# Scatter of an edge network: three of seven groups per block as bf16 products of the message's three parts

## The diff under test

In groups 0, 2 and 4 of each block the message, in fp32, is used as three bf16 parts. The first part is the upper half of each fp32 word, read with a stride of two bf16 elements. VectorE subtracts it from the message into one of two new buffers (`left_e`); the upper half of that is the second part. GpSimd subtracts once more, into a buffer of `hot_e`, and the upper half of that is the third. TensorE multiplies the three parts, as the stationary operand, with the bf16 one-hots straight from the loaded tile. The other four groups are as before. `hot_e` has six buffers instead of eight, and the load of the one-hots into `hot_in` waits for TensorE's scatter (`act_summed`) instead of GpSimd's conversion (`dst_hot`).

```diff
--- before.py
+++ after.py
@@ -43,6 +43,8 @@
 ARENA = 35200
 NA = 9
 NH = 8
+NE = 6
+SPLIT = (0, 2, 4)
 
 SLOTS = 128
 SB = NT + 1
@@ -266,7 +268,8 @@
         px = e1_at([NP_, NT, PIECES, HID], BF16)
         act_out = [e1_at([128, 4 * HID]) for _ in range(4)]
         hot_in = [e1_at([128, SB, 128], BF16) for _ in range(2)]
-        hot_e = [e1_at([128, 4, 128]) for _ in range(NH)]
+        hot_e = [e1_at([128, 4, 128]) for _ in range(NE)]
+        left_e = [e1_at([128, 4 * HID]) for _ in range(2)]
         assert e1_at.at <= rest_at
         e2_at = Carver(arena, rest_at)
         src_row = [e2_at([128, SB * SLOTS], F16) for _ in range(2)]
@@ -2706,7 +2709,7 @@
                 if d == 0:
                     sp.wait_ge(sem("z_mm"), 3 * NT)
                 if d >= 2:
-                    sp.wait_ge(sem("dst_hot"), 7 * (d - 1))
+                    sp.wait_ge(sem("act_summed"), 7 * (d - 1))
                 sp.dma_start(hot_in[d % 2].rearrange("p j n -> p (j n)"), hot_out[d])\
                     .then_inc(sem(f"hot_back{d % 2}"), 16)
                 if d >= 2:
@@ -2739,6 +2742,15 @@
 
         def hup_left(c):
             return p3_left[:, 0:chunk(c), :]
+
+        def split_no(s):
+
+            d, g = divmod(s, 7)
+            return len(SPLIT) * d + SPLIT.index(g)
+
+        def split_at(n):
+
+            return 7 * (n // len(SPLIT)) + SPLIT[n % len(SPLIT)]
 
         def pe_edge2(pe):
             pe.wait_ge(sem("rows_in"), 64)
@@ -2779,8 +2791,15 @@
                     pe.wait_ge(sem("dst_hot"), s + 1)
                     pe.wait_ge(sem("act_relued"), s + 1)
                     for k, j in enumerate(groups(d)[g]):
-                        ins = M(bank(4 + d % 2, NP_), act_out[s % 4][:, k * HID:(k + 1) * HID],
-                                hot_e[s % NH][:, k, 0:NP_], start=j == 0, stop=j == NT, skip_group_check=True)
+                        at = slice(k * HID, (k + 1) * HID)
+                        if g in SPLIT:
+                            low = hot_e[s % NE].rearrange("p j n -> p (j n)")
+                            for piece, x in enumerate((act_out[s % 4], left_e[split_no(s) % 2], low)):
+                                ins = M(bank(4 + d % 2, NP_), hi(x[:, at]), hot_in[d % 2][:, j, 0:NP_],
+                                        start=j + piece == 0, stop=False, skip_group_check=True)
+                        else:
+                            ins = M(bank(4 + d % 2, NP_), act_out[s % 4][:, at],
+                                    hot_e[s % NE][:, k, 0:NP_], start=j == 0, stop=j == NT, skip_group_check=True)
                     ins.then_inc(sem("act_summed"), 1)
                 for c in range(NCH):
                     if step == hid_step(c):
@@ -2841,10 +2860,16 @@
                 js = groups(d)[g]
                 if g == 0:
                     pool.wait_ge(sem(f"hot_back{d % 2}"), hot_landed(d, 0))
-                if s >= NH:
-                    pool.wait_ge(sem("act_summed"), s - NH + 1)
-                nc.gpsimd.tensor_copy(hot_e[s % NH][:, 0:len(js), :], hot_in[d % 2][:, js[0]:js[0] + len(js), :])\
-                    .then_inc(sem("dst_hot"), 1)
+                if s >= NE:
+                    pool.wait_ge(sem("act_summed"), s - NE + 1)
+                if g in SPLIT:
+                    n = split_no(s)
+                    pool.wait_ge(sem("left_made"), n + 1)
+                    nc.gpsimd.tensor_tensor(hot_e[s % NE].rearrange("p j n -> p (j n)"), left_e[n % 2],
+                                            hi(left_e[n % 2]), ALU.subtract).then_inc(sem("dst_hot"), 1)
+                else:
+                    nc.gpsimd.tensor_copy(hot_e[s % NE][:, 0:len(js), :], hot_in[d % 2][:, js[0]:js[0] + len(js), :])\
+                        .then_inc(sem("dst_hot"), 1)
 
         def act_edge2(act):
             act.wait_ge(sem("rows_in"), 64)
@@ -2916,6 +2941,13 @@
                         dve.wait_ge(sem("act_relued"), step - 1)
                     V.tensor_tensor(pre[step % 2][:, 0:m], bank(step % 4, m),
                                     e1_in[d % 2][:, 4 * g * HID:4 * g * HID + m], ALU.add).then_inc(sem("e1_added"), 1)
+                if 1 <= step <= G7 and (step - 1) % 7 in SPLIT:
+                    n = split_no(step - 1)
+                    if n >= 2:
+                        dve.wait_ge(sem("act_summed"), split_at(n - 2) + 1)
+                    dve.wait_ge(sem("act_relued"), step)
+                    x = act_out[(step - 1) % 4]
+                    V.tensor_tensor(left_e[n % 2], x, hi(x), ALU.subtract).then_inc(sem("left_made"), 1)
                 if step < G7 and d + 1 < NT:
                     if g == 1:
                         src_tables(d + 1)
```

## The program it belongs to

```python
row, col = (edge_index[0], edge_index[1])
h = jnp.concatenate([x[row], edge_attr], axis=1)
h = jax.nn.relu(h @ W1 + b1)
h = h @ W2 + b2
agg = scatter_mean(h, col, x.shape[0])
g = jnp.concatenate([x, agg], axis=1)
g = jax.nn.relu(g @ W3 + b3)
return g @ W4 + b4
```

## The kernel as it stood

| | |
|---|---|
| time, median of 3 | 1709.36 us (1708.71 to 1716.31) |
| profiled execution, its time and its span | 1712.08 us, span 1709.1 us |
| mean granted TensorE clock | 0.858 of full speed |
| edge stage, first to last start of a scatter matmul (L2782) | 791.5 to 1073.1 us |
| TensorE busy, window 850 to 900 us | 50.00 of 50 us, clock 1.00 |
| VectorE, ScalarE, GpSimd busy there | 29.70, 20.03, 20.68 us |
| DMA share and rate there | 0.81, 300 GB/s |

### One profiled run, no edit

One profiled execution on the slowest core, in us unless ns is written; L12 is line 12 of the kernel. 1 busy time (PEld: TensorE's weight loads), 2 busy tenths in 40 slices (PEclk: granted clock), 3 DMA queues, 4 the chain that ended last, 5 costly groups with the idle time before them and its releaser, 6 DMA issues.

```text
span 1709.1 us, 49710 instructions
## 1 busy us (share of the span) xinstructions
PE 1364.5 (80%) x20633; PEld 1255.9 (73%) x20634; DVE 1136.0 (66%) x3467; ACT 604.3 (35%) x1401; POOL 757.7 (44%) x806
## 2 busy tenths in 40 slices
PE   5766654747575799968999999699999977899994
PEld 5645543636454588968999999599888867889994
DVE  8756454645555643555565555699899876889886
ACT  0036543535454522114334444366666652000000
POOL 0777777777777500012444443000000004788994
PEclk9957766766675799977999999799999987999998
DMA  9338665656656754754887886665656412345442
GB/s 360 90 134 292 219 219 198 248 190 220 219 199 233 289 233 162 288 193 151 305 315 296 306 301 238 218 231 211 243 218 220 165 61 99 145 157 186 166 163 62
DMA packets 89281, 360.78 MB, mean 211 GB/s; under 512 B 24935, under 2 KB 38426, under 8 KB 82074
## 3 DMA queue, kind: packets, MB, share of 16 engines
q1 hardware_dynamic: 75739, 349.84, 56.0%
q0 software_dynamic: 13312, 7.69, 1.8%
HBM read 250.77 MB, written 106.68 MB: 209 GB/s over the span
## 4 chain that ended last, share of the span: by engine, by line
PE 44%; POOL 26%; DVE 13%; issue 10%; ACT 3%; DMA 2%; SPq 1%; POOLq 0%; DVEq 0%; ACTq 0%
POOL recs L2141 23%; PE ps L2782 9%; PE ps L3370 7%; PE ps L2485 7%; PE ps L2770 7%; PE ps L3035 5%; PE ps L3384 3%; PE ps L3020 2%; DMA recs<-arena 2%; SPq L460 1%; DVE y L3193 1%; DVE arena L2978 1%; DVE arena L2979 1%; POOL arena L3423 1%; POOL arena L3420 1%
## 5 line engine op out<-in xcount | busy, mean ns | idle before, releaser
L2141 POOL DMA_INDIRECT recs<-arena x416 | 413.0, 993 | 166.3 <-issue 125.6
L3420 POOL TENSOR_TENSOR arena<-arena 128x512 f32<-128x512 f32 x100 | 117.5, 1175 | 395.7 <-DVE arena L3493 395.6
L2846 POOL CAST arena<-arena 128x512 f32<-128x512 bf16 (+1 forms) x175 | 117.9, 676 | 360.1 <-PE ps L2782 185.6
L3370 PE MATMUL ps<-arena 125*128 125x64 bf16 x5850 | 192.3, 195 | 16.7 <-issue 11.5
L3370 PEld LDWEIGHTS ps<-arena 125*128 125x128 bf16 x5850 | 187.3, 99 | 18.6 <-issue 12.7
L2917 DVE TENSOR_TENSOR arena<-ps,arena 128x512 f32<-128x512 f32 (+1 forms) x175 | 114.2, 653 | 120.1 <-PE ps L2770 117.1
L2782 PE MATMUL ps<-arena 128*128 128x125 f32 x1300 | 182.3, 282 | 0.0
L2872 ACT ACTIVATE arena<-arena 128x512 f32<-128x512 f32 (+1 forms) x175 | 105.1, 600 | 172.7 <-DVE arena L2917 172.7
L2782 PEld LDWEIGHTS ps<-arena 128*128 128x128 f32 x1300 | 158.8, 192 | 0.0
L2267 DVE TENSOR_TENSOR arena<-arena 128x25 f32<-128x25 int32 x25 | 4.9, 196 | 212.8 <-DMA arena<-recs 185.1
L2485 PE MATMUL ps<-agg,arena 125*128 125x193 bf16 (+1 forms) x1250 | 144.1, 288 | 1.3 <-DVE yn L2503 1.3
(11 more groups left out here) (370 smaller groups left out, 2617.0 us busy)
## 6 DMA issues: line engine op xcount, KB each, us to landing
arena<-ids_out SPq DMA_DIRECT2D x100, 832.0 KB, 6.3
arena<-hot_out SPq DMA_DIRECT2D x75, 832.0 KB, 6.2
arena<-e_out SPq DMA_DIRECT2D x25, 1664.0 KB, 7.0
arena<-adj_out SPq DMA_DIRECT2D x41, 800.0 KB, 6.7
e_out<-arena SPq DMA_DIRECT2D x25, 1024.0 KB
hot_out<-arena SPq DMA_DIRECT2D x25, 832.0 KB, 8.5
adj_out<-arena SPq DMA_DIRECT2D x25, 800.0 KB, 5.8
e_out<-arena SPq DMA_DIRECT2D x25, 640.0 KB
```

Of the source, the lines that this page charges most:

```text
L2141: nc.gpsimd.indirect_dma_start(out=recs, out_offset=bass.IndirectOffsetOnAxis(ap=slot_row[:, t:t + 1], axis=0), in_=rec_in[:, t, :], in_of ...
L2846: nc.gpsimd.tensor_copy(hot_e[s % NH][:, 0:len(js), :], hot_in[d % 2][:, js[0]:js[0] + len(js), :])\
L3370: ins = M(bank(step % 4, C, k * C), hot_r[d % 2][r][0:NP_, j * SLOTS:(j + 1) * SLOTS], px3[:, block_of(d, j), piece, r * C:(r + 1) * C], s ...
L3420: nc.gpsimd.tensor_tensor(x[:, 1, 0:m], x[:, 0, 0:m], hi(x[:, 0, :])[:, 0:m], ALU.subtract)\
```

## A guess before measuring

TensorE's matmul queue was taken to bound the edge stage; shorter matmuls save 20 us, late loads at block starts lose most, remainders just fit, 5 us stay: 1704 us, 8 times in 10 within 1689 to 1722.

## Measured

Slower: a run takes 1.6% more time than it did.

| | before | after |
|---|---|---|
| time, median | 1709.42 us (1705.94 to 1716.31, 10 runs) | 1738.16 us (1732.07 to 1747.79, 9 runs) |
| ratio | | 1.0162, 95% interval 1.0140 to 1.0184 |
| span of the profiled execution | 1709.1 us | 1734.3 us |
| edge stage, first gather matmul to last scatter record | 786.8 to 1073.1 = 286.3 us | 784.7 to 1096.5 = 311.8 us |

The kernel became 1.6% slower, about 29 us. Between the two profiled executions the edge stage grew by 25.5 us and the whole span by 25.2 us, so what the profiles show of the difference lies where the change acts.

A forecast was written before the change was run, and what follows sets the result against it.

The forecast's parts named there:

- TensorE's queue bounds the stage: Edge network's stage, 791 to 1073 us: TensorE busy all the time at full clock, 282 us for 25 blocks, 11.3 us each.
- three bf16 products for one fp32 matmul save 20 us: Scatters: 12 bf16 matmuls, 0.67 us, replace eight fp32 records, 0.94 us; 0.27 us for each of 75 groups, 20 us.
- Sum, remainder and subtraction, 2.7 us, just fit into 2.8 us of other work: VectorE and GpSimd, from next group's gather result to the scatter: 2.7 us against about 2.8 us of TensorE's other work.
- The e1 load goes out about 6 us before the first sum's turn: SyncE's queue: e1 rows behind 0.8 MB of one-hots land about 9 us after issue instead of 6.9, ids after 11.
- Following two blocks from issue to issue: VectorE stalls at each block's start: two blocks 22 to 23 us, 11.0 to 11.4 per block; 5 us of saving stay.
- On the other side: Strongest way to a slower kernel, edge stage: 11.9 us per block, kernel 1724 us; slower was given 0.30.
- the burst lands still later: First half of the slower case: the burst of loads at each block's start lands later still; 11.9 us per block.
- the waits lower the clock: Second half of the slower case: TensorE's waits lower its clock; 11.9 us per block, kernel 1724 us.

## Review

### Why the prediction was wrong

It forecast 1704 us within 1689 to 1722; measured were 1738.16 us. The main cause of the slowdown is the late load: the one-hots now wait for the scatter, and the e1 rows and ids wait behind them in one queue. With the change kept whole and only e1 and ids issued ahead of the one-hots, the kernel took 1707.7 us instead of 1738.16: 30 us, more than the 29 us by which the change was slower than before.

Taking the two causes away one by one gives the account, in medians (us) and, in brackets, the length of the edge stage in the profiled execution:

| | loads as changed | e1 and ids early |
|---|---|---|
| with remainders | 1738.16 (311.8) | 1707.7 (285.1) |
| without (part of the sum left out) | 1711.07 (290.9) | 1688.91 (265.9) |

The kernel before took 1709.42 us, with a stage of 286.3 us. From the shorter matmuls alone the late loads cost 25.0 us of stage, the remainders 19.2 us, and both together 45.9 us, 1.7 us more than their sum. In medians it is 22, 19 and 49 us; the profiles put most of those 8 us between sum and whole outside the stage, and one of the four medians rests on four runs between 1683.01 and 1691.26 us. So the stage grew by 25.5 us because 20.4 us were saved and 45.9 us lost. Where 45.9 us were lost, the forecast had about 15, all of them for the late loads and nothing for the remainders.

1. *TensorE's queue bounds the stage, and three bf16 products for one fp32 matmul save 20 us.* Right. The bf16 scatter of a group took 0.66 us of the queue against 0.95, and with both causes away the stage was 20.4 us shorter than before and the kernel took 1688.91 us instead of 1709.42. The weights with a stride of two elements load as fast as packed ones: their records are 98 ns, like the gather's. The Trainium skill, page "TensorE: Matmul & The Clock Gate", section "Weight-path perf modes — Fast Weight Load (FWL) and DoubleRow", gives the read pattern of the fast weight load as packed or strided; the trace agrees.

2. *Sum, remainder and subtraction, 2.7 us, just fit into 2.8 us of other work, so the remainders cost nothing.* This step failed. With loads in time they cost 19 us (1707.7 against 1688.91 us). The chain was sized right: undisturbed it takes 2.73 us. But the 2.8 us of other work are those of group 0. In group 4 TensorE has only 2.61 us, and the scatter comes 0.12 us late in 13 of 25 blocks. Two disturbances were in the trace of before as well: VectorE's source table of 1.08 us runs right behind the place where the remainder of group 0 was put, and the finished nodes' norm stands in the same VectorE queue. Beside the table GpSimd's subtraction took 1.72 us instead of 1.04. With the table moved ahead the kernel took 1701.75 us, so this was 6 us of the 19. The norm holds up the scatter of group 4 by 1.47 us in five blocks, 7 us. The remaining 6 us are the 0.12 us of group 4 and some 4 us of group 0, where the table, now ahead of a sum, still delays the chain.

3. *The e1 load goes out about 6 us before the first sum's turn instead of seven groups ahead, lands after about 9 us, the ids after 11 us.* Right: in one block of the profile it was issued 5.7 us before the first gather was done, and in the median it landed in 9.1 us, the ids in 10.6.

4. *Following two blocks from issue to issue gives 22 to 23 us, so 11.0 to 11.4 us per block, and most of the 20 us is lost.* The direction was right and the term too small: about 15 us, where the late loads cost 25 us of stage even without remainders. The arithmetic is loose too: half of 23 is 11.5, and the middle of the band, 11.2 us, would leave 2 us of the saving and not 5. After the change the one-hot load was issued at 800.01 us for block 2 and at 1075.20 us for block 24: 275.2 / 22 = 12.5 us per block, 25.0 for two, with the remainders' share in it. From the first sum to the scatter of group 0 a block took 4.1 us; the chain of 2.7 and one more sum of 0.65 make 3.4, and the stretched subtraction the other 0.7. And the path was drawn through the scatters only. VectorE's stall also delayed what stood behind it in its queue: with the remainders left out and the loads late, TensorE waited 10 us for the norm's `xn`, and the kernel took 1711.07 us.

5. *On the other side: the burst lands still later, or the waits lower the clock, 1724 us.* The burst landed when expected; the second half came true in small part. In the profiled execution two idle stretches of 3.4 and 3.5 us before scatters went with stretches at 1.2 GHz. From start to start, four groups of matmuls that take 0.66 + 0.67 + 0.94 + 0.67 = 2.94 us at 2.4 GHz took 5.56 us (985.71 to 991.27) and 4.57 us (1038.43 to 1043.00), so 4.2 us were lost. This belongs to the late loads and not to their meeting with the remainders: with the remainders left out two stretches of about 3.4 us were at 1.2 GHz as well, while with early loads the clock stayed at 2.4 GHz from 803 to 1060 us, though the remainders were in.

Put into the kernel before, the late load alone cost less: 10 us (1719.77 us, ratio 1.0060), 9.0 us of stage, although VectorE waited 57 us for e1. With the shorter groups of the change and no remainders it cost 25.0 us, with the remainders 26.7 us. So it is the shorter groups that took away most of the slack, and the longer way from sum to scatter added little to that.

### What to carry to other kernels

When a buffer gets a new, later reader, look at what stands behind its load in the same queue: here the e1 rows and ids behind the one-hots, whose own buffers did not wait for that reader, did the damage, at 30 us for an order of three issues. Work moved to idle engines costs nothing only if its whole chain has slack against the consumer's lead; work out that lead for every place where the chain stands, not for one, sum the chain with the neighbours that share its queues, and take a margin of 0.1 us as a wait. And judge a delay on the schedule that the change leaves: the same late load cost 9 us of the stage with the long groups and 25 us with the short ones.

### What the runs showed of the hardware

- GpSimd's fp32 subtraction of 128x512 took 1.04 us alone and 1.72 us where VectorE's 128x3328 comparison from f16 to bf16 (1.08 us) had started 0.25 us earlier: 24 of the 75 with early loads, none once the comparison was moved, and the mean fell from 1252 to 1039 ns. The Trainium skill, page "SBUF — State Buffer", section "SBUF: two separate sides", says that an operation of VectorE in a two-port mode and one of GpSimd exclude each other for the whole of the first. By that rule, as an estimate from these records, the subtraction would end 1.04 us after the comparison, at 923.22 + 1.04 = 924.26 us; the trace has 924.11, so it agrees within 0.15 us. No record says in which mode the comparison ran.
- Idle stretches of TensorE of 3.4 and 3.5 us were each followed by some microseconds at 1.2 GHz (granted 0.50 from 985.7 to 991.2 us), at which twelve bf16 scatter matmuls took 1.42 us instead of 0.82 and eight fp32 records 2.01 us instead of 1.11. The length of the last idle stretch alone does not decide it: one of 3.1 us, ended at 934.7 us in the same execution, was not followed by a fall (1.00 from 934 to 938 us), while one of 2.3 us, in the kernel before with the late loads, was (0.50 from 862 to 865 us). Idle stretches of 1.3 us, with early loads, were followed by none.
